# A decoder block on one core: its first steps rebuilt, the scan one tile behind, four buffers deep

## The chip, the core and the metric

The kernel runs on one core of a Trainium2 chip, in one launch. The metric is device time in microseconds, the median of three runs. The core's engines are TensorE (PE, with its weight loads as PEld), VectorE (DVE), ScalarE (ACT), GpSimd (POOL), and SyncE (SP), which here only issues DMAs. Each works off its own list of instructions in the order in which they are written; a semaphore holds one back until another engine or a DMA has come far enough.

## What is computed

Three sublayers, each followed by a residual sum and a layer norm, on x of 4 x 256 x 256 (batch, sequence, width):

```python
x = layernorm(x + attention(x))                 # 16 heads of 128, 4 kv groups, causal
x = layernorm(x + selective_scan(ctx, gate=x))  # d_inner 256, 16 states, conv of 4 taps
x = layernorm(x + ffn(x))                       # relu MLP + top-2 routing weight * expert
# selective scan, per channel d and state n, over the 256 positions:
#   u = silu(conv(ctx @ in_w) + conv_b);  dt = softplus(dt_w @ (xproj @ u)[0:8] + dt_b)
#   h = h * exp(dt * A[d, n]) + dt * u * B[n];  y[d] = sum_n h * C[n] + D[d] * u
#   output = y * silu(x)
```

## The kernel before

**The steps.** A loop of 17 steps (`STEPS`) runs over the 16 attention units (4 batches x 4 groups). In step s, PE computes the scores of unit s, the q/k/v of unit s+1 (three parts through one PSUM bank, `w_ps`), and the transposes, the product with v and the output projection of unit s-1. The q/k/v products use a split of x and of the weights into two f16 halves (`xT_hi`, `xT_lo`, `wqkv_hi`, `wqkv_lo`), since three f16 products are cheaper than one in f32. POOL makes the high halves of the weights (`wq_high`) and DVE the low ones (`wq_low`), per group of 768 columns. Unit 0 is computed in f32.

In each step ACT does eight exponentials (`top_exp`, `bottom_exp`), copies q, k/v and the transposes out of PSUM, and copies the head outputs (`copy_out`). DVE does the row maxima (`row_max`) and inverts the sums (`invert_sums`); POOL multiplies the rows by them (`scale_rows`, eight instructions a unit, which PE's transposes of the next step wait for). `scores_top(i)` waits until k and v of its unit are copied and all exponentials of unit i-1 are done (`exp_done`).

**The scan.** 32 tiles (4 batches x 8 pairs of states) of 128 x 1024 elements run beside the attention, two a step: step s takes tiles 2s-2 and 2s-1. A tile is four exponentials on ACT (`scan_decay`), then on DVE the drive (`drive_in`), the scan itself (`scan`) and the product with C (`times_c`), then a DMA issued by POOL that adds the tile to the sum (`accumulate`; `acc_done` counts them, each waits for the landing of the one before). After the eighth tile of a batch a further DMA folds the two halves of the sum, which `gate` on DVE needs; PE's `gated_transposes` wait for the gate. Buffers `decay`, `drive` and `h_st` hold two tiles each, in the space of `wqkv_f`, so a tile's exponentials wait for the scan two tiles earlier, and a tile's scan for the landing of the sum two tiles earlier.

**Ahead of the scan.** The input projection and the convolution (`first_tap` on ACT, three `conv_taps` each on DVE) come in two chunks of two batches, c = 0 and 1. Then per chunk: `conv_silu`, `x_proj` on PE, `xdbl_copy`, `dt_proj` on PE, `dt_copy`, `soft_exp`, `soft_log`, then `series`, `small_of`, `softplus` and `dt_u` on DVE. Silu and the exponentials lie in two tables of ACT; a switch is an ACT_TABLE_LOAD. Chunk 0 goes through before and in step 0; the Silu of chunk 1 stands in step 1 between two table loads.

**The end.** After step 16 DVE adds the projection of the last batch (`add_projection`), POOL works out its norm (`norm_scale`), and DVE adds up the last sum (`fold_last`) and gates; PE, ACT and DVE then do the last batch's FFN in small pieces.

## Time and profile before

| what | us |
|---|---|
| median of 3 runs (lowest, highest) | 318.43 (318.03, 318.98) |
| the profiled execution's own time | 318.98 |
| its span in the trace | 317.0 |
| start of PE's step 0, 1, 2, 3 | 16.37, 31.05, 53.94, 71.61 |
| start of PE's step 4, 5, 6, 7 | 88.69, 103.08, 117.48, 134.56 |
| start of PE's step 15 | 265.17 |

The span runs from the first instruction to the last; 1.98 us of the execution's own time lie around it. A step of PE starts with the matmul that writes the causal mask (L388). In a row of the timeline the first number is the start, the second the duration in us, then engine, line, operation, what is written and read, and the count; a bracket gives the idle time of the engine just before and what ended it. Rows with a count join instructions that follow one another.

### The profile page before, as it was taken

How to read it: one execution, taken by the hardware profiler on the slowest of the kernel's cores; microseconds unless marked ns; L12 is line 12 of the kernel's file. 1: busy time of each engine (PE TensorE's matmuls, PEld its weight loads, DVE VectorE, ACT ScalarE, POOL GpSimd, SP SyncE). 2: the span in 40 equal slices, each digit the busy share in tenths (PEclk: the TensorE clock that was granted, in tenths of full speed). 3: DMA queues.
4: the chain of work that ended last, by engine and by line, in shares of the span. 5: the costliest groups of instructions: out<-in, count | busy, mean ns of one | idle time of the engine just before them, and what ended most of it. 6: DMA issues, size and time to landing. Idle time of an engine off the chain costs nothing. (4 is left out here: it accounts for less than half of the span.)

```text
span 317.0 us, 5401 instructions
## 1 busy us (share of the span) xinstructions
PE 288.0 (91%) x1864; PEld 244.8 (77%) x1864; DVE 252.3 (80%) x323; ACT 227.5 (72%) x645; POOL 146.9 (46%) x182
## 2 busy tenths in 40 slices
PE   3996975999999998999999999999999999799594
PEld 3654844888789896888898889898888988577373
DVE  0394698977669999998765997995839979995776
ACT  2498567968885887788866699697857896944453
POOL 2264509862922949757453262755531718112100
PEclk9999897899999999999999999999999999989989
DMA  7988402585754262576585353556781544354211
GB/s 244 363 279 226 183 0 78 180 180 137 192 108 98 103 152 81 124 180 150 123 203 124 88 145 68 166 101 167 159 206 34 163 89 150 66 101 90 42 35 66
DMA packets 19099, 43.15 MB, mean 136 GB/s; under 512 B 3321, under 2 KB 9985, under 8 KB 19073
## 3 DMA queue, kind: packets, MB, share of 16 engines
q0 software_dynamic: 5408, 15.99, 27.8%
q1 hardware_dynamic: 13664, 26.82, 25.3%
q8 instruction: 15, 0.25, 0.3%
q14 instruction: 12, 0.09, 0.1%
HBM read 25.64 MB, written 1.18 MB: 85 GB/s over the span
## 5 line engine op out<-in xcount | busy, mean ns | idle before, releaser
L1300 POOL TENSOR_SCALAR e_sb<-e_sb,rsum 128x128 f32<-128x128 f32 x120 | 100.1, 851 | 40.6 <-DVE rsum L948 40.6
L976 DVE TENSOR_TENSOR_SCAN wqkv_f<-wqkv_f 128x1024 f32<-128x1024 f32 x32 | 73.8, 2306 | 5.8 <-DMA y_sb<-wqkv_f 4.5
L442 PE MATMUL proj_ps<-wp_f,o_sb 128*128 128x256 f32 x256 | 61.6, 384 | 0.4 <-ACT o_sb L696 0.4
L1290 POOL DMA_DIRECT2D y_sb<-wqkv_f x27 | 23.0, 851 | 74.9 <-DVE wqkv_f L985 35.9
L712 ACT ACTIVATE wqkv_f<-dt,a_mat 128x255 f32<-128x255 f32 x128 | 54.1, 498 | 4.8 <-DVE wqkv_f L1167 2.4
L944 DVE TENSOR_REDUCE negmax<-s_ps 128x2 f32<-128x512 f32 (+1 forms) x48 | 31.5, 682 | 28.9 <-PE s_ps L391 27.7
L442 PEld LDWEIGHTS proj_ps<-wp_f,o_sb 128*128 128x128 f32 x256 | 46.9, 193 | 6.2 <-ACT o_sb L696 0.8
L428 PE MATMUL o_ps<-pt_sb,kv_sb 128*128 128x256 f32 x128 | 39.8, 393 | 4.8 <-ACT pt_sb L690 4.6
L326 PE MATMUL w_ps<-xT_hi,wqkv_hi 128*128 128x256 f16 x150 | 41.0, 273 | 0.6 <-ACT q_sb L659 0.6
L696 ACT ACTIVATE o_sb<-o_ps 128x512 f32<-128x512 f32 x32 | 19.0, 595 | 30.8 <-PE o_ps L429 30.8
L327 PE MATMUL w_ps<-xT_lo,wqkv_hi 128*128 128x256 f16 x150 | 40.9, 273 | 0.0
L328 PE MATMUL w_ps<-xT_hi,wqkv_lo 128*128 128x256 f16 x150 | 40.9, 273 | 0.0
L968 DVE TENSOR_TENSOR wqkv_f<-du,b_row 128x1024 f32<-128x1024 f32 x32 | 39.4, 1230 | 0.0
L690 ACT ACTIVATE pt_sb<-pt_ps 128x384 f32<-128x384 f32 x64 | 31.4, 490 | 6.5 <-PE pt_ps L416 6.4
L985 DVE TENSOR_TENSOR wqkv_f<-wqkv_f,c_row 128x1024 f32<-128x1024 f32 x28 | 34.6, 1236 | 0.9
L416 PE MATMUL pt_ps<-ident,e_sb 128*128 128x128 f32 x192 | 31.7, 274 | 2.7 <-POOL e_sb L1300 1.5
L401 PE MATMUL s_ps<-kv_sb,q_sb 128*128 128x256 f32 x128 | 33.5, 393 | 0.0
L681 ACT ACTIVATE e_sb<-s_ps,negmax 128x256 f32<-128x256 f32 x64 | 30.3, 494 | 0.0
L416 PEld LDWEIGHTS pt_ps<-ident,e_sb 128*128 128x128 f32 x192 | 22.8, 141 | 7.2 <-issue 2.3
L429 PEld LDWEIGHTS o_ps<-pt_sb,kv_sb 128*128 128x128 f32 x128 | 24.9, 195 | 3.5
L676 ACT ACTIVATE e_sb<-s_ps,negmax 128x128 f32<-128x128 f32 x64 | 22.5, 362 | 7.0 <-DVE negmax L944 6.9
L401 PEld LDWEIGHTS s_ps<-kv_sb,q_sb 128*128 128x128 f32 x128 | 23.0, 200 | 4.2 <-issue 0.3
(193 smaller groups left out, 517.2 us busy)
## 6 DMA issues: line engine op xcount, KB each, us to landing
y_sb<-wqkv_f POOLq DMA_DIRECT2D x27, 512.0 KB, 4.8
b_row<-bc_rows SPq DMA_DIRECT2D x16, 512.0 KB, 4.2
c_row<-bc_rows SPq DMA_DIRECT2D x16, 512.0 KB, 4.5
wp_f<-in_wpT SPq DMA_DIRECT2D x1, 2048.0 KB, 12.9
wqkv_f<-in_wqkvT SPq DMA_DIRECT2D x1, 1536.0 KB, 7.5
resid<-in_x SPq DMA_DIRECT2D x1, 1024.0 KB, 5.2
y_sb<-u POOLq DMA_DIRECT2D x4, 256.0 KB, 3.7
wqkv_f<-in_wqkvT SPq DMA_DIRECT2D x1, 768.0 KB, 6.7
```

Of the source, the lines that this page charges most:

```text
L326: pe.matmul(o, lh, rh, start=k == 0, stop=False)
L327: pe.matmul(o, lh, rl, start=False, stop=False)
L328: m = pe.matmul(o, ll, rh, start=False, stop=k == n - 1)
L401: m = pe.matmul(o[:, n, :], q_sb[:, q0:q0 + P], kv_sb[:, i % 3, 0:S], start=False, stop=True, skip_group_check=True)
L416: m = pe.transpose(pt_ps[:, n * P:(n + 1) * P], e_sb[:, i % 2, h, n * P:(n + 1) * P], ident[:])
L428: pe.matmul(o, kv_sb[:, i % 3, S:S + D], p_t[:, 0:S], start=True, stop=False, skip_group_check=True)
L442: m = pe.matmul(proj_ps[:, a * HID:(a + 1) * HID], o_sb[:, h, a * P:(a + 1) * P], wp_f[:, g * QPG + h, :], start=g == h == a == 0, stop=g ...
L712: e = act.activation(decay[:, t % 2, at + 1:at + S], dt[:, j, b * S + 1:(b + 1) * S], ACT.Exp, scale=a_mat[:, j, 2 * m + n:2 * m + n + 1])
L968: dve.tensor_tensor(four(drive[:, t % 2, :]), du[:, :, tokens(b)].unsqueeze(1).broadcast_to((P, 2, DT, S)), rows.unsqueeze(2).broadcast_to ...
L976: dve.tensor_tensor_scan(h_st[:, t % 2, :], decay[:, t % 2, :], drive[:, t % 2, :], 0.0, ALU.mult, ALU.add).then_inc(scan_done, 1)
L985: dve.tensor_tensor(h if m else y_sb[:, b % 2, :, :, :], h, rows.unsqueeze(2).broadcast_to((P, 2, DT, S)), ALU.mult).then_inc(hc_done, 1)
L1300: pool.tensor_scalar(e, e, rsum[:, i % 2, 2 * h + n:2 * h + n + 1], 1.0, ALU.mult, ALU.mult).then_inc(e_scaled, 1)
```

## The change

1. POOL gets a function `split_first`: it scales, rounds and subtracts the weights of group 1 in four instructions, where it made the high half in one and DVE the low half in one. The other groups follow as before, and DVE's `wq_low` of all three stands after the row maxima of step 0.
2. DVE does the twelve `conv_taps` in one piece, ahead of step 0's row maxima.
3. ACT does `xdbl_copy(0)`, `q_copy(1, 0)`, the Silu of chunk 1 and `q_copy(1, 1)` ahead of the one table load, then the exponentials of unit 0 with `kv_copy(1)` between them, and only then `dt_copy`, `soft_exp` and, in step 1, `soft_log`. Two table loads go.
4. The scan runs a tile behind: step 1 takes tile 0, steps 2 to 7 tiles 2s-3 and 2s-2, step 8 three tiles (13, 14, 15), later steps as before. In step s the exponentials of its second tile stand at the top and those of the next step's first tile in the middle.
5. `decay` gets space of its own and four buffers; `h_st` has four in the space of `wqkv_f`; `drive` keeps two. The waits reach back four tiles. The last sums go into `resid` in place of `res3`.
6. On DVE `invert_sums` stands right after the first tile's `times_c`. On POOL the fold is a step of its own after `scale_rows` of steps 5, 9 and 13; the low half of the rest of x (`x_low`) stands after `scale_rows(1)`, `skip(0)` after `scale_rows(2)`. In step 3 ACT does `kv_copy` and `pt_copy(j, 3)` ahead of `soft_exp(1)` and `soft_log(1)`.

```diff
+FIRST_TILES = ([], [0], [1, 2], [3, 4], [5, 6], [7, 8], [9, 10], [11, 12], [13, 14, 15])
+def scan_tiles(s):
+    return FIRST_TILES[s] if s < len(FIRST_TILES) else [2 * s - 2, 2 * s - 1]
+def decay_tiles(s, place):
+    tiles = scan_tiles(s)
+    if s == 1:
+        return {"middle": [0], "end": [1]}.get(place, [])
+    if place == "top":
+        return tiles[1:2]
+    return tiles[2:] + scan_tiles(s + 1)[:1] if place == "middle" and 0 < s < LAST else []
...
-                if t >= 2:
-                    act.wait_ge(scan_done, t - 1)
+                if t >= RING:
+                    act.wait_ge(scan_done, t - RING + 1)
...
             conv_silu(0)
+            xdbl_copy(0)
+            q_copy(1, 0)
+            conv_silu(1)
+            q_copy(1, 1)
             act.preload_act_table_set("natural_log_exp_and_others")
...
-                if t >= 3 and (t - 2) % TPB:
-                    dve.wait_ge(acc_done, 16 * sums_upto(t - 2))
+                if t >= RING and (t - RING) % TPB:
+                    dve.wait_ge(acc_done, 16 * sums_upto(t - RING))
...
-                if m == TPB - 1:
-                    pool.wait_ge(acc_done, 16 * sums_upto(t))
-                    pool.dma_start(y_sb[:, b % 2, 0, :, :], y_sb[:, b % 2, 1, :, :], accum_op=ALU.add).then_inc(acc_done, 16)
+            def fold_halves(b):
+                pool.wait_ge(acc_done, 16 * (SUMS * (b + 1) - 1))
+                pool.dma_start(y_sb[:, b % 2, 0, :, :], y_sb[:, b % 2, 1, :, :], accum_op=ALU.add).then_inc(acc_done, 16)
...
+            def split_first():
+                w = slice(GW, 2 * GW)
+                pool.wait_ge(wq_loaded[1], 16)
+                pool.tensor_scalar(wqkv_f[:, :, w], wqkv_f[:, :, w], W_SCALE, 1.0, ALU.mult, ALU.mult).then_inc(wq1_scaled, 1)
+                pool.wait_ge(wq1_scaled, 1)
+                pool.tensor_scalar(wqkv_hi[:, :, w], wqkv_f[:, :, w], 1.0, 1.0, ALU.mult, ALU.mult).then_inc(wq_hi_done, 1)
+                pool.wait_ge(wq_hi_done, 1)
+                for kk in range(KT):
+                    pool.tensor_tensor(wqkv_lo[:, kk, w], wqkv_f[:, kk, w], wqkv_hi[:, kk, w],
+                                       ALU.subtract).then_inc(wq1_lo_done, 1)
...
                 if 0 < s < NG - 1:
                     scale_rows(s)
+                if s in (5, 9, 13):
+                    fold_halves((s - 5) // NKV)
                 if s == 1:
+                    x_low()
+                if s == 2:
                     skip(0)
-                if s:
-                    accumulate(2 * s - 1)
+                for t in scan_tiles(s)[1:]:
+                    accumulate(t)
```

The order of ACT's instructions at the start of the kernel, before, from the Silus of chunk 0 on (`a_mat` is the scan's A, `sp` and `du` take `dt_copy`):

```order
L670 ACTIVATE u<-dt,cb 128x512 x2
L820 ACT_TABLE_LOAD
L821 ACTIVATE a_mat<-a_mat 128x32
L676 ACTIVATE e_sb,esum<-s_ps,negmax 128x128 x4
L681 ACTIVATE e_sb,esum<-s_ps,negmax 128x256 x2
L718 ACTIVATE xdbl<-t_ps 40x512
L659 ACTIVATE q_sb<-w_ps 128x512
L723 ACTIVATE sp<-pt_ps,dtb 128x512
L724 ACTIVATE du<-pt_ps,dtb 128x512
```

The same place on ACT now:

```order
L696 ACTIVATE u<-dt,cb 128x512 x2
L743 ACTIVATE xdbl<-t_ps 40x512
L685 ACTIVATE q_sb<-w_ps 128x512
L696 ACTIVATE u<-dt,cb 128x512 x2
L685 ACTIVATE q_sb<-w_ps 128x512
L849 ACT_TABLE_LOAD
L850 ACTIVATE a_mat<-a_mat 128x32
L702 ACTIVATE e_sb,esum<-s_ps,negmax 128x128 x4
L691 ACTIVATE kv_sb<-w_ps 128x512
L707 ACTIVATE e_sb,esum<-s_ps,negmax 128x256 x4
L748 ACTIVATE sp<-pt_ps,dtb 128x512
L749 ACTIVATE du<-pt_ps,dtb 128x512
```

The copies, the second pair of Silus and k/v now stand ahead of the last exponentials, and everything of the softplus behind them.

ACT in step 1, before, from `q_copy(2, 1)` on (`decay` is called `wqkv_f` here):

```order
L659 ACTIVATE q_sb<-w_ps 128x512
L857 ACT_TABLE_LOAD
L670 ACTIVATE u<-dt,cb 128x512 x2
L859 ACT_TABLE_LOAD
L690 ACTIVATE pt_sb<-pt_ps 128x384
L696 ACTIVATE o_sb<-o_ps 128x512
L712 ACTIVATE wqkv_f<-dt,a_mat 128x255 x8
L718 ACTIVATE xdbl<-t_ps 40x512
L665 ACTIVATE kv_sb<-w_ps 128x512
L690 ACTIVATE pt_sb<-pt_ps 128x384
```

The same place now:

```order
L685 ACTIVATE q_sb<-w_ps 128x512
L716 ACTIVATE pt_sb<-pt_ps 128x384
L722 ACTIVATE o_sb<-o_ps 128x512
L737 ACTIVATE decay<-dt,a_mat 128x255 x4
L743 ACTIVATE xdbl<-t_ps 40x512
L691 ACTIVATE kv_sb<-w_ps 128x512
L716 ACTIVATE pt_sb<-pt_ps 128x384
L737 ACTIVATE decay<-dt,a_mat 128x255 x4
L722 ACTIVATE o_sb<-o_ps 128x512
```

Both table loads and the Silus have left, and the second tile's four exponentials stand behind k/v and the last copy of the transposes.

POOL around the first fold, before: the last sum of batch 0 and the fold, then the scaling of unit 5 (first of its eight):

```order
L1290 DMA y_sb<-wqkv_f 128x1024
L1293 DMA y_sb<-y_sb 128x512
L1300 TENSOR_SCALAR e_sb<-e_sb,rsum 128x128
L1300 TENSOR_SCALAR e_sb<-e_sb,rsum 128x256
```

POOL there now, from the last of unit 5's eight on:

```order
L1323 TENSOR_SCALAR e_sb<-e_sb,rsum 128x256
L1316 DMA y_sb<-y_sb 128x512
L1369 TENSOR_SCALAR u<-u,d_col 128x512 x2
L1312 DMA y_sb<-wqkv_f 128x1024
```

The fold has moved from ahead of unit 5's eight scalings to behind them.

## Rows read from the trace of the kernel before

**Rows 1.** The page, part 1: busy time, share of the span, instructions

```profile
PE 288.0 (91%) x1864; PEld 244.8 (77%) x1864; DVE 252.3 (80%) x323; ACT 227.5 (72%) x645; POOL 146.9 (46%) x182
```

**Rows 2.** Windows: us, busy us of each engine (instructions), granted clock, DMA

```profile
31.00:34.40 3.40, 3.35 (x13) 3.02 (x14) 0.69 (x1) 0.27 (x2) 3.32 (x4) 0.50 1.00 323
...
53.90:58.20 4.30, 4.30 (x17) 3.56 (x15) 4.16 (x4) 3.71 (x9) 4.30 (x3) 0.50 0.89 277
...
153.00:170.00 17.00, 17.00 (x117) 15.15 (x116) 11.51 (x11) 10.61 (x34) 8.49 (x12) 1.00 0.61 140
```

**Rows 3.** Timeline of PE, steps 0 to 2

```profile
19.52 1.91 PE L454 MATMUL t_ps<-u,xp_w 128*40 128x512 f32 x4
...
31.05 0.61 PE L388 MATMUL s_ps<-mask_b,ident_b 128*128 128x512 bf16 x1 [2.31 <-ACT kv_sb L665]
...
43.14 1.91 PE L454 MATMUL t_ps<-u,xp_w 128*40 128x512 f32 x4 [2.35 <-ACT u L670]
...
52.51 1.22 PE L428 MATMUL o_ps<-pt_sb,kv_sb 128*128 128x256 f32 x2 [3.31 <-ACT pt_sb L690]
...
53.94 0.63 PE L388 MATMUL s_ps<-mask_b,ident_b 128*128 128x512 bf16 x1
```

**Rows 4.** Timeline of ACT, steps 0 and 1

```profile
20.43 0.37 ACT L676 ACTIVATE e_sb<-s_ps,negmax 128x128 f32<-128x128 f32 x1 [0.41 <-DVE negmax L944]
...
21.81 0.48 ACT L681 ACTIVATE e_sb<-s_ps,negmax 128x256 f32<-128x256 f32 x1
...
24.52 0.69 ACT L723 ACTIVATE sp<-pt_ps,dtb 128x512 f32<-128x512 f32 x1 [0.73 <-PE pt_ps L462]
...
28.37 1.06 ACT L728 ACTIVATE sp<-sp 128x1024 f32<-128x1024 f32 x1
...
30.42 0.58 ACT L665 ACTIVATE kv_sb<-w_ps 128x512 f32<-128x512 f32 x1
...
41.76 1.33 ACT L670 ACTIVATE u<-dt,cb 128x512 f32<-128x512 f32 x2
...
43.11 1.28 ACT L859 ACT_TABLE_LOAD   x1
...
47.82 3.30 ACT L712 ACTIVATE wqkv_f<-dt,a_mat 128x255 f32<-128x255 f32 x8 [2.44 <-DVE wqkv_f L1167]
```

**Rows 5.** Timeline of DVE, steps 0 and 1

```profile
13.02 2.31 DVE L937 SCALAR_TENSOR_TENSOR dt<-pt_ps,cw,dt 128x510 f32<-128x510 f32 x3 [7.59 <-ACT dt L646]
...
44.10 3.42 DVE L925 SCALAR_TENSOR_TENSOR wqkv_lo<-wqkv_f,wqkv_hi 128x1536 f16<-128x1536 f32 x2
```

**Rows 6.** Timeline of POOL, steps 0 to 2

```profile
10.68 1.48 POOL L1276 TENSOR_SCALAR wqkv_hi<-wqkv_f 128x1536 f16<-128x1536 f32 x1 [8.16 <-DMA wqkv_f<-in_wqkvT]
...
32.66 3.24 POOL L1327 TENSOR_TENSOR xT_lo<-xT_f,xT_hi 128x768 f16<-128x768 f32 x2
...
47.85 12.16 POOL L1300 TENSOR_SCALAR e_sb<-e_sb,rsum 128x128 f32<-128x128 f32 x8 [11.95 <-DVE rsum L948]
```

**Rows 7.** Timeline of PE, end of step 3

```profile
87.93 0.70 PE L428 MATMUL o_ps<-pt_sb,kv_sb 128*128 128x256 f32 x2 [1.26 <-ACT pt_sb L690]
```

**Rows 8.** Timeline of POOL in steps 5 and 6

```profile
117.38 10.11 POOL L1300 TENSOR_SCALAR e_sb<-e_sb,rsum 128x128 f32<-128x128 f32 x8
```

**Rows 9.** Line L1293, the folds: us from issue to landing

```profile
DMA to landing us min/median/max: 3.2/3.2/3.2
```

**Rows 10.** Timeline of PE, the first gated transposes, in step 6

```profile
131.09 0.60 PE L473 MATMUL t_ps<-ident,sp 128*128 128x128 f32 x4
```

**Rows 11.** Timeline of DVE, the end

```profile
290.65 2.29 DVE L976 TENSOR_TENSOR_SCAN wqkv_f<-wqkv_f 128x1024 f32<-128x1024 f32 x1 [3.43 <-DMA y_sb<-wqkv_f]
...
294.85 0.68 DVE L1035 TENSOR_TENSOR resid<-proj_ps,resid 128x512 f32<-128x512 f32 x1
```

**Rows 12.** Timeline of PE, the last projection

```profile
291.65 1.98 PE L442 MATMUL proj_ps<-wp_f,o_sb 128*128 128x256 f32 x8
```

**Rows 13.** Timeline of POOL, the end

```profile
291.06 0.84 POOL L1290 DMA_DIRECT2D y_sb<-wqkv_f  x1 [4.18 <-DMA y_sb<-wqkv_f]
```

More of the change, by code:

```diff
@@ L825, in _ @@
                 more = s + 1 < NG
-                if s == 2:
-                    scan_decay(2)
-                if s > 1 and 2 * s - 1 < TILES:
-                    scan_decay(2 * s - 1)
+                for t in decay_tiles(s, "top"):
+                    scan_decay(t)
                 if i < NG:
@@ L837, in _ @@
                     bottom_exp(i, 1)
-                if s == 0:
-                    xdbl_copy(0)
-                if more:
+                if more and s:
                     q_copy(s + 1, 0)
-                if s == 0:
-                    dt_copy(0, 0)
                 if i < NG:
@@ L849, in _ @@
                 phases(tail_at(ACT_TAIL, s, "0"))
-                if more:
+                if more and s:
                     q_copy(s + 1, 1)
                 if s == 0:
+                    dt_copy(0, 0)
                     dt_copy(1, 0)
-                    soft_exp(0)
-                    soft_log(0)
-                if s == 1:
-                    act.preload_act_table(ACT.Silu)
-                    conv_silu(1)
-                    act.preload_act_table_set("natural_log_exp_and_others")
                 if j >= 0:
@@ L864, in _ @@
                 phases(tail_at(ACT_TAIL, s, "a"))
-                if s == 1:
-                    scan_decay(0)
-                    scan_decay(1)
-                if s > 1 and 2 * s < TILES:
-                    scan_decay(2 * s)
+                for t in decay_tiles(s, "middle"):
+                    scan_decay(t)
                 if s == 1:
@@ L873, in _ @@
                     dt_copy(s - 2, 1)
+                if more and s:
+                    kv_copy(s + 1)
+                if s == 0:
+                    soft_exp(0)
+                if j >= 0:
+                    pt_copy(j, 3)
                 if s == 3:
@@ L876, in _ @@
                     soft_log(1)
-                if more:
-                    kv_copy(s + 1)
-                if j >= 0:
-                    pt_copy(j, 3)
+                for t in decay_tiles(s, "end"):
+                    scan_decay(t)
                 phases(tail_at(ACT_TAIL, s, "b"))
@@ L1139, in _ @@
             dve.tensor_tensor(xT_lo[:, :, 0:S], xT_f[:, :, 0:S], xT_hi[:, :, 0:S], ALU.subtract).then_inc(x_lo_done, 1)
-            conv_taps(0, 0)
-            conv_taps(0, 1)
-            wq_low(1)
+            for c in range(2):
+                conv_taps(c, 0)
+                conv_taps(c, 1)
             for s in range(STEPS):
                 i, j = s, s - 1
-                t0, t1 = 2 * s - 2, 2 * s - 1
+                t0, rest = (scan_tiles(s) or [None])[0], scan_tiles(s)[1:]
                 if i < NG:
@@ L1154, in _ @@
                 if s == 0:
-                    conv_taps(1, 0)
-                    conv_taps(1, 1)
-                    wq_low(2)
+                    for g in LOW_ORDER:
+                        wq_low(g)
+                    dve.wait_ge(wq_lo_done, len(LOW_ORDER))
+                    dve.wait_ge(wq1_lo_done, KT)
+                    dve.memset(decay[:].rearrange("p m (c l) -> p (m c) l", l=S)[:, :, 0:1], 0.0).then_inc(zero_done, 1)
                 if s == 1:
@@ L1189, in _ @@
                     times_c(t0)
-                    drive_in(t1)
-                if s:
-                    scan(t1)
-                    times_c(t1)
+                for t in rest:
+                    if t != rest[0]:
+                        drive_in(t)
+                    scan(t)
+                    times_c(t)
                 phases(tail_at(DVE_TAIL, s, "b"))
```

59 lines of the change are left out of this document (32 added, 27 removed).

## The prediction

> **What bounds the kernel now.** First the page's busy times: PE is at work for 91% of the span, DVE 80%, ACT 72%, POOL 46% [rows 1]. An average doesn't say where the other 9% lie, so next the windows. In a middle stretch, of step 8, PE is busy for 17.00 of 17 us at granted clock 1.00 [rows 2]: there nothing but PE counts, and a step costs its matmuls. In the beginning it is otherwise. The timeline of PE shows three idle times that all end with ACT: 2.31 us ahead of step 1's scores (ended by the copy of k and v), 2.35 ahead of x_proj of chunk 1 (the Silus), 3.31 ahead of the last product with v in step 1 (the copy of a transpose) [rows 3]. Two of them are followed by stretches at clock 0.50, the lower of the two levels (1.2 GHz for 2.4): 3.4 us from 31.0 on and 4.30 us in step 2 from 53.9 on, PE being busy in both all through [rows 2]. Step 1 lasts 22.9 us and step 2 17.7 (starts in the table). So the question is when ACT lets PE begin each of steps 1 and 2. At the end there is a second place: DVE's last scan waits 3.43 us for the landing of a sum [rows 11].
>
> **Start of step 1: no gain.** I lay ACT's new order out with its old durations. x_proj of chunk 0 ends at 21.43 [rows 3]. `xdbl_copy` then takes 0.5, and q's first copy follows at 22.9, when its matmuls are done. The Silus of chunk 1 need twelve conv taps: DVE's four groups of 2.31 less overlap, from 13.02 [rows 5], end at 22.0, so they are no wait. Silus 1.33 [rows 4]: 24.7. PE meanwhile does `dt_proj`, and q's second half, so that copy ends at about 25.95. Table 1.28, `a_mat` 0.2, four top exponentials (0.37 each, overlapping: 1.4): 28.8. k/v copy 0.5, four bottom ones (0.48 each, overlapping: 1.8) [rows 4]: 31.1. `scores_top(1)` waits for these, so it starts at 31.2, where it started at 31.05 [rows 3]. The softplus work (four halves of `dt_copy` at 0.69 less overlap, 2.3, and two of 1.06 [rows 4]) leaves this path, but Silus, table and a later begin take its place. PE's idle time grows from 2.3 to about 3.5 and I take the clock behind it as before. POOL's four split instructions start at 10.7, where the first high half was made in 1.48; two such and two subtractions of 1.62 are 6.2 us [rows 6]. Their end, 17, is well ahead of PE's need at 21.4.
>
> **Inside step 1: 5.8 us.** The softplus work now runs from 31.1 to 34.5, so the exponentials of unit 1 begin 0.4 later than before, and `soft_log`, behind the first copy of a transpose, holds the rest of ACT up by 1.0. PE's second q part starts at 39.35 and ends at 40.8. From here the path is PE's own: transposes 0.35 and a product with v 0.65 (41.7), x_proj without its wait of 2.35 (43.5), k/v's part 1.35 (44.85), transposes 0.35, product 0.65, projection 1.75, product 0.65: 48.2. Step 2 then starts at 48.15 for 53.94 [rows 3]. ACT has to keep up: `dt` is ready at 43.1 (DVE's seven softplus instructions as before, 6.5 us behind the row maxima), four decays are half of the eight's 3.30 [rows 4], 44.8, then xdbl, k/v and the transposes' copy to 46.3; PE wants that copy at 47.6. Margin 1.3 us. Gone from this chain are four decays (1.7), two table loads (2.56) and the Silus (1.33), and DVE's two `wq_low` of 3.42 [rows 5], behind which stood the memset that the decays waited 2.44 for [rows 4]. The `wq_low`s now lie in DVE's wait of step 0; without that cover they would cost 3.4 again.
>
> **Step 2 at full clock: 2.15 us.** No idle time over 1 us is left behind step 1's start, so the stretch of 4.30 us at 0.50, in which PE was busy throughout [rows 2], should run at full clock and take 2.15. It doesn't come back wholly if something other than PE's rate sets a part of the step: bound 1.
>
> **Step 3: 1.26 us.** PE waits 1.26 for a copy [rows 7] that on ACT stands behind `soft_exp(1)` and `soft_log(1)`; now it stands ahead of them. They run in ACT's next wait.
>
> **Step 6: minus 1.05 us.** The fold goes behind `scale_rows(5)`. That doesn't start sooner: POOL's in-order list now has the sum of tile 6 and then that of tile 7 in front of it, and the second waits for the landing of the first, as the fold did. So POOL is done at 117.38 + 10.11 = 127.5 [rows 8] on the old clock, the fold lands 3.2 later [rows 9], 130.7, and the gate's two products (0.7 each) end at 132.1. PE's gated transposes began at 131.09 without waiting [rows 10], so they come 1.0 to 1.1 late. Bounds: 0, if POOL's scalings gain from the earlier `invert_sums`, and 2.2, if `x2` of the next step is late again. Batches 1 and 2 have a whole step between fold and gate.
>
> **The end: 1.2 us.** With four buffers the last scan doesn't wait [rows 11]. DVE is then free before PE: `add_projection` waits for the last projection, at 291.65 + 1.98 = 293.63 [rows 12], instead of starting at 294.85 [rows 11]. Of 3.43 us only 1.2 come back. The next limit is near: the last sum, issued at 291.06 [rows 13], lands at about 295.8, and `fold_last` would want it at 297.1.
>
> **Edits at nothing.** The third tile in step 8 costs DVE 4.8 us, in a step in which it is busy for 11.51 of 17 us; ACT, busy for 10.61 [rows 2], gets one tile's exponentials more (1.7), ahead of two copies that PE wants over 2 us later. Ring buffers, `resid` for `res3` and the later loads of B and C (still a step ahead) change no wait of PE. Bound: 0 to 1 us together.
>
> **POOL, the weak place.** `scale_rows(1)` takes 12.16 us for eight instructions [rows 6], since DVE runs scans and products without a gap; the two of `x_low` took 3.24 alone [rows 6] and now stand behind it, ahead of the sum of tile 1 and `scale_rows(2)`. At the mean of 1.52 an instruction POOL goes from 44.2 to 56.4, `x_low` to 61 or at most 64, when DVE idles between its steps, and PE wants `x_low` and the first head of unit 2 at 67: nothing lost. The Trainium skill, page SBUF — State Buffer, section Who interferes with whom, has it that a VectorE instruction with two SBUF inputs and a GpSimd instruction that reads SBUF exclude each other for a whole instruction, the first to start winning. The rows agree as far as they go (1.52 here for an instruction of at most 256 columns, 1.48 for one of 1536 [rows 6]), and by that rule `x_low` either waits for DVE's gap, which is the 64 above, or holds DVE up by 1.6 once; the sum stays.
>
> **Sum.** 5.8 + 2.15 + 1.26 + 1.2 - 1.05 = 9.4 us. The profiled execution: span 317.0 - 9.4 = 307.6, time 318.98 - 9.4 = 309.6. It lay 0.55 over the median, so the median should go from 318.43 to 309.0.
>
> **Rivals.**
> A, more than that: the clock behind step 1's start is no longer halved where PE is busy (half of 3.4: 1.7), and step 6's gate isn't late (1.05). For it: the idle time itself may now hold the slow stretch. 309.0 - 2.8 = 306.2. Chance 0.15.
> B, POOL's or ACT's backlog eats a part: ACT's margin of 1.3 in step 1 is missed, or `x_low` and `scale_rows(2)` hold PE for 2 to 4 us in step 3. Against it the margins above; for it, that they are sums of many small terms. 311 to 313. Chance 0.22.
> C, the gain doesn't reach the end: steps 1 and 2 shrink, but DVE or the chain of sums sets the later steps, so that only the end's 1.2 and 1 or 2 more remain. Against it: PE busy 17.00 of 17 [rows 2]. About 316. Chance 0.07.
> D, the other side: slower by POOL alone. If each of its instructions beside DVE took 2.5 us, as behind a scan and not 1.52, `scale_rows(1)` would end at 64, `x_low` (two of 1.62 + 2.5) at 72.5 and the first head of unit 2 at 78, 11 us after PE wants it: 309.0 + 11 = 320. It decides from a mean of about 2.4 on. Against it: the scans are a third of DVE's instructions, and the mean in the very same work is 1.52. Chance 0.06.
> The forecast keeps 0.50.
>
> **How the numbers follow.** The forecast's own terms give 306.5 to 311 (its bounds: step 6 0 to 2.2, step 8 to 1, clock one stretch of 1.7 either way). The range takes in A and B: 304.5 to 314, leaving out C, D and some of B and A's far ends, about 0.2. About 0.3% is what a measurement of this kernel can tell from no change, 1 us. Faster by more: forecast, A, B and most of C, 0.91; within: 0.03 (the rest of C, a mild D); slower: 0.06.
>
> **What would show it.** In the changed profile: step 1's first mask matmul at 31 +- 0.5 with an idle time of 3.5 before it; no idle time over 1 us in the rest of step 1; step 2's at 48.2; clock 1.00 in step 2; no wait at the end of step 3; a wait of PE of about 1 us for the gate in step 6; no wait of the last scan, the last norm's chain starting when PE's last projection ends. The prediction is wrong if step 2 starts after 50, if PE waits for POOL in step 3, or if any step from 8 on lasts over 1 us longer than before.

## The result, and the profile after

| what | before | after |
|---|---|---|
| median of eight runs on one chip, us (lowest, highest) | 318.44 (317.77, 319.93) | 316.1 (312.35, 318.05) |
| ratio of the times, 95% interval | | 0.9889 (0.9852, 0.9925) |
| profiled execution: time, span, mean granted clock | 318.98, 317.0, 0.973 | 316.02, 314.1, 0.965 |

The forecast was 309.0 us, with a range from 304.5 to 314. The median lies outside that range. The kernel became faster by 1.1% in the ratio, which is 3.5 us, where 3% was forecast; the medians of the table lie 2.3 us apart. The ratio leaves out the changed kernel's execution of 318.05 us, which was in the chip's slower state. Against the profiled execution before, 9.4 us were to go, and 2.9 us went.

The starts of PE's steps, read as before from the matmuls of the mask, tell where:

| stretch | before, us | after, us | gained | predicted |
|---|---|---|---|---|
| start of step 0 | 16.37 | 15.53 | 0.84 | 0 |
| step 0 | 14.68 | 14.97 | -0.29 | 0 |
| step 1 | 22.89 | 18.21 | 4.68 | 5.8 |
| step 2 | 17.67 | 15.55 | 2.12 | 2.15 |
| step 3 | 17.08 | 15.55 | 1.53 | 1.26 |
| steps 4 and 5 | 28.79 | 28.79 | 0.00 | 0 |
| **step 6** | 17.08 | 24.09 | **-7.01** | **-1.05** |
| step 7 | 16.74 | 15.72 | 1.02 | 0 |
| steps 8 to 14 | 113.87 | 114.41 | -0.54 | 0 |
| from step 15's start to the end | 51.83 | 51.28 | 0.55 | 1.2 |

At the start of step 6 the changed kernel was 8.9 us ahead (108.60 for 117.48). One step took back 7.0 of it, and the next returned 1.0.

First the beginning. The windows of the changed kernel (us, busy us of each engine with instructions, granted clock, DMA share, GB/s), beside [rows 2]:

```profile
30.50:36.10 5.60, 5.60 (x19) 4.63 (x20) 1.47 (x3) 4.62 (x13) 4.69 (x9) 0.50 0.53 208
...
48.70:53.00 4.30, 4.30 (x33) 3.81 (x31) 4.11 (x5) 4.09 (x15) 4.30 (x7) 1.00 0.00 0
126.80:131.60 4.80, 4.79 (x15) 4.07 (x16) 4.67 (x4) 0.00 (x0) 4.80 (x3) 0.50 0.59 113
```

Step 2's 4.3 us at clock 0.50 are at 1.00 now, with 33 matmuls in them where there were 17. Step 1's stretch is longer than it was (5.6 us of PE's work for 3.4), and there is a new one from 126.8 on. The timeline of PE in step 1, beside [rows 3], shows how it got there:

```profile
30.50 0.59 PE L414 MATMUL s_ps<-mask_b,ident_b 128*128 128x512 bf16 x1 [3.55 <-ACT e_sb L707]
...
42.16 1.91 PE L480 MATMUL t_ps<-u,xp_w 128*40 128x512 f32 x4
...
48.71 0.38 PE L414 MATMUL s_ps<-mask_b,ident_b 128*128 128x512 bf16 x1
```

The idle time ahead of the scores is 3.55 us (3.5 predicted), x_proj of chunk 1 waits for nothing, and step 2 starts at 48.71 (48.15 predicted). ACT's timeline, beside [rows 4], has the predicted order of Silus, q's second copy and table; the softplus work follows the last exponential, from 30.20 on.

```profile
22.53 1.32 ACT L696 ACTIVATE u<-dt,cb 128x512 f32<-128x512 f32 x2
24.51 0.60 ACT L685 ACTIVATE q_sb<-w_ps 128x512 f32<-128x512 f32 x1 [0.65 <-PE w_ps L352]
25.12 1.28 ACT L849 ACT_TABLE_LOAD   x1
```

POOL's split of group 1, beside [rows 6], ends at 18.07 (17 predicted), and PE's first product with group 1 starts at 20.52:

```profile
14.81 3.26 POOL L1344 TENSOR_TENSOR wqkv_lo<-wqkv_f,wqkv_hi 128x768 f16<-128x768 f32 x2
```

Now step 6. PE, where [rows 10] had no idle time:

```profile
113.67 0.55 PE L442 MATMUL pt_ps<-ident,e_sb 128*128 128x128 f32 x3 [1.85 <-POOL e_sb L1323]
...
126.81 1.11 PE L499 MATMUL t_ps<-ident,sp 128*128 128x128 f32 x4 [4.46 <-DVE sp L1039]
...
129.00 3.20 PE L468 MATMUL proj_ps<-wp_f,o_sb 128*128 128x256 f32 x8
```

It waits 4.46 us for the gate (`gate` on DVE), and behind that wait it works at half clock: the eight products of the projection take 3.20 us, 1.89 elsewhere in the step. PE is busy all through 4.8 us at 0.50, which costs 2.4. Together with 0.3 more of the wait for the scaled exponentials (1.85, before 1.52) that is 7.2 us, for 7.0 lost. DVE was waiting too, for the fold:

```profile
125.29 0.69 DVE L1036 TENSOR_TENSOR sp<-sp,resid 128x512 f32<-128x512 f32 x1 [5.49 <-DMA y_sb<-y_sb]
126.02 0.74 DVE L1039 TENSOR_TENSOR sp<-y_sb,sp 128x512 f32<-128x512 f32 x1
```

POOL, beside [rows 8]: the sums of tiles 6 and 7, the scalings of unit 5, the fold.

```profile
102.89 0.85 POOL L1312 DMA_DIRECT2D y_sb<-wqkv_f  x1
111.15 0.84 POOL L1312 DMA_DIRECT2D y_sb<-wqkv_f  x1 [7.41 <-DMA y_sb<-wqkv_f]
111.73 8.29 POOL L1323 TENSOR_SCALAR e_sb<-e_sb,rsum 128x128 f32<-128x128 f32 x8
119.98 0.84 POOL L1316 DMA_DIRECT2D y_sb<-y_sb  x1
```

Tile 6's sum needs 8.26 us, from its issue at 102.89 to the next issue at 111.15, and the scalings stand behind it. In the kernel before, the sum at this place (tile 7's) needed 5.11:

```profile
111.69 0.86 POOL L1290 DMA_DIRECT2D y_sb<-wqkv_f  x1
116.80 0.83 POOL L1293 DMA_DIRECT2D y_sb<-y_sb  x1 [4.24 <-DMA y_sb<-wqkv_f]
```

Both were issued at the same point, 5.7 and 5.8 us ahead of step 6's start. The fold of the changed kernel, issued at 119.98, has landed when DVE goes on at 125.29, 5.3 us later; before it took 3.2 [rows 9]. In the changed kernel tile 6's sum and the fold each have one of SP's loads close ahead:

```profile
102.62 0.32 SPq L310 DMA_DIRECT2D c_row<-bc_rows  x1
...
119.71 0.32 SPq L310 DMA_DIRECT2D c_row<-bc_rows  x1
```

Each is 512 KB and was issued 0.27 us before POOL's transfer. In the kernel before, the load of C came 5 us behind the fold (121.84 and 116.80), and the nearest load ahead of the fold, of B, 2.4 us before it (114.43).

The end, beside [rows 11] and [rows 12]:

```profile
291.26 0.69 DVE L1058 TENSOR_TENSOR resid<-proj_ps,resid 128x512 f32<-128x512 f32 x1 [2.14 <-PE proj_ps L468]
```

```profile
289.24 1.98 PE L468 MATMUL proj_ps<-wp_f,o_sb 128*128 128x256 f32 x8
...
301.32 1.06 PE L619 MATMUL s_ps<-wqkv_hi 128*128 128x512 f16 x2
302.18 0.45 PE L639 MATMUL pt_ps<-ident,sp 128*128 128x128 f32 x2
```

DVE's addition now waits for the last projection, as predicted, and starts 28.44 us into step 15 and not 29.68: 1.24 gained. But 0.6 of it goes behind that: PE at half clock is still at products when DVE's `x2` is ready at 301.54, and its transposes start at 302.18.

### The profile page after: what moved, and what is told of

Same layout as the page of the kernel before. It is cut to its first block and busy times, and to the rows that moved or that the text cites. A ratio compares the mean times of both kernels' runs of the same rounds, so it can differ in the third digit from the quotient of the medians.

```text
span 314.1 us, 5402 instructions
## 1 busy us (share of the span) xinstructions
PE 287.5 (92%) x1864; PEld 244.6 (78%) x1864; DVE 254.7 (81%) x322; ACT 224.1 (71%) x643; POOL 154.5 (49%) x185
## 5 line engine op out<-in xcount | busy, mean ns | idle before, releaser
L1323 POOL TENSOR_SCALAR e_sb<-e_sb,rsum 128x128 f32<-128x128 f32 x120 | 103.5, 1057 | 19.2 <-DVE rsum L971 19.2
L999 DVE TENSOR_TENSOR_SCAN wqkv_f<-decay,wqkv_f 128x1024 f32<-128x1024 f32 x32 | 76.1, 2379 | 1.7 <-ACT decay L737 0.2
L468 PE MATMUL proj_ps<-wp_f,o_sb 128*128 128x256 f32 x256 | 63.6, 393 | 0.4 <-ACT o_sb L722 0.4
L737 ACT ACTIVATE decay<-dt,a_mat 128x255 f32<-128x255 f32 x128 | 54.0, 499 | 0.8 <-DVE dt L1155 0.8
L468 PEld LDWEIGHTS proj_ps<-wp_f,o_sb 128*128 128x128 f32 x256 | 48.3, 199 | 6.7 <-ACT o_sb L722 0.8
L454 PE MATMUL o_ps<-pt_sb,kv_sb 128*128 128x256 f32 x128 | 39.0, 386 | 0.2 <-ACT o_sb L722 0.2
L1008 DVE TENSOR_TENSOR wqkv_f<-wqkv_f,c_row 128x1024 f32<-128x1024 f32 x28 | 36.5, 1305 | 0.9
L685 ACT ACTIVATE q_sb<-w_ps 128x512 f32<-128x512 f32 x30 | 18.2, 606 | 12.1 <-PE w_ps L352 12.1
```

Of the source, the lines that this page charges most:

```text
L454: pe.matmul(o, kv_sb[:, i % 3, S:S + D], p_t[:, 0:S], start=True, stop=False, skip_group_check=True)
L468: m = pe.matmul(proj_ps[:, a * HID:(a + 1) * HID], o_sb[:, h, a * P:(a + 1) * P], wp_f[:, g * QPG + h, :], start=g == h == a == 0, stop=g ...
L737: e = act.activation(decay[:, t % RING, at + 1:at + S], dt[:, j, b * S + 1:(b + 1) * S], ACT.Exp, scale=a_mat[:, j, 2 * m + n:2 * m + n + 1])
L999: dve.tensor_tensor_scan(h_st[:, t % RING, :], decay[:, t % RING, :], drive[:, t % 2, :], 0.0, ALU.mult, ALU.add).then_inc(scan_done, 1)
L1008: dve.tensor_tensor(h if m else y_sb[:, b % 2, :, :, :], h, rows.unsqueeze(2).broadcast_to((P, 2, DT, S)), ALU.mult).then_inc(hc_done, 1)
L1323: pool.tensor_scalar(e, e, rsum[:, i % 2, 2 * h + n:2 * h + n + 1], 1.0, ALU.mult, ALU.mult).then_inc(e_scaled, 1)
```

## The experiments

The theory after the result (F): the fold reaches the gate 4.46 us late because POOL's chain of sums, scalings and fold runs late against the steps since the scan lags a tile, and because SP's loads lengthen the landings; behind the idle time PE's clock is at half for 4.8 us. Rivals: the half clock would have fallen somewhere else anyway (C, another one than the prediction's rival C), or DVE or the chain of sums sets the later steps, so that they take back what step 6 gains (L). In the expectations the kernels go by their labels: e4 is the fold in the middle of the scalings, e8 the one with fourteen idle products, e9 the one with the Silus put back. Each ratio is against the kernel before on the same chip, with its 95% interval.

**DVE adds the halves.** No fold transfer at all; one more DVE addition in the gate.

```diff
-SUMS = TPB + 1
+SUMS = TPB
...
-                if s in (5, 9, 13):
-                    fold_halves((s - 5) // NKV)
...
+                    dve.tensor_tensor(y0, y0, y1, ALU.add).then_inc(fold_done, 1)
```

> The changed kernel, but the two halves of a batch's sum are added by DVE inside the gate (one product-sized add of 0.7 us) and not by a DMA that POOL issues. Theory F (the fold comes too late in step 6: PE waits 4.46 us for the gate, and the slow clock behind it costs another 2.4): both vanish, step 6 lasts about 17.3 us instead of 24.1, the time falls from 316.1 to about 309.5. Rival C (the slow clock falls somewhere in any case, the fold only decides where): the 4.46 goes, a slow stretch comes elsewhere, about 312. Rival L (DVE or the chain of sums sets the later steps, the beginning's gain is lost there anyway): step 6 is shorter and steps 7 to 10 longer by as much, the time stays at 315 to 316.

Measured: 312.0 us (308.76 to 313.23), ratio 0.9761 (0.9661 to 0.9862). Step 6 lasts 18.27 us, and the wait for the gate is a quarter of what it was, with no half clock behind it:

```profile
122.74 0.66 PE L499 MATMUL t_ps<-ident,sp 128*128 128x128 f32 x4 [1.00 <-DVE sp L1042]
```

So the late fold is the cause of the long step. The time missed its forecast of 309.5 by 2.5 us and is the number that rival C had, but not for C's reason: from 35.4 us to 270.8 no stretch at half clock appears. DVE's addition took 1.88 us and not 0.7, which covers the 1.00 of the wait that is left. Steps 11 and 14 grew from 16.07 and 14.97 in the changed kernel to 16.66 and 15.52; whether DVE's additional work does that was not tried. Step 7 lasts 16.66 where it had 15.72. That much, 0.9, L has right: what is gained in step 6 is in part lost in step 7.

**Only the clock.** Eighteen products nobody reads, ahead of the gated transposes.

```diff
+                if b == 0:
+                    pe.wait_ge(dt_out, 4)
+                    for _ in range(18):
+                        pe.matmul(t_ps, wqkv_hi[:, 0, 0:P], wqkv_hi[:, 1, 0:512], start=True, stop=True)
                 pe.wait_ge(gated_ready, b + 1)
```

> The changed kernel with 18 idle matmuls of 128 x 512 (about 0.22 us each, 4 us in all, into a bank that the gated transposes overwrite) on PE ahead of the first gated transposes, so that PE works while it waits for the gate. The wait itself stays. Theory F: the clock stays at 1.00 through step 6, the 2.4 us of half speed come back, step 6 lasts 21.7 instead of 24.1, the time is about 313.7. Rival C: no change of step 6 beyond 0.5 or a slow stretch elsewhere, 316. Rival L: 315 to 316.

Measured: 313.17 us (312.43 to 313.47), ratio 0.9819 (0.9752 to 0.9886). The timeline of PE:

```profile
122.25 4.05 PE L495 MATMUL t_ps<-wqkv_hi 128*128 128x512 f16 x18
126.48 0.66 PE L503 MATMUL t_ps<-ident,sp 128*128 128x128 f32 x4 [0.19 <-DVE sp L1043]
```

The gate's transposes start 17.8 us into the step (18.2 in the changed kernel), but the four take 0.66 and not 1.11, and step 6 lasts 21.35 for 24.09. Of these 2.7 us 2.4 are the clock and 0.35 a shorter wait for the exponentials (1.50); what is left over the 17.08 of before, 4.3, is the lateness. C falls: no other stretch at half clock appeared in its place in this one profile (of the changed kernel's others, those in step 1 and at the very end are here too, and the one at 275 us is not). Step 7 takes 0.9 of the 2.7 back (16.66 for 15.72).

**The fold in the middle of the scalings** (the fold inside, e4).

```diff
                 for h in range(QPG):
+                    if i == 5 and h == 2:
+                        fold_halves(0)
...
-                if s in (5, 9, 13):
+                if s in (9, 13):
```

> The changed kernel with the first fold between the fourth and the fifth of unit 5's eight scalings on POOL, not behind the eighth. Theory F: it is issued at 116 instead of 120 and lands at 119 to 121, the gate ends by 122.5, PE waits at most 0.5 us for it, clock 1.00, step 6 about 17.5 us, the time about 310. The other half of the scalings comes 1 us later, which may cost PE 0 to 1 us. Rival C: 312. Rival L: 315 to 316.

Measured: 309.15 us (308.89 to 309.69), ratio 0.9699 (0.9633 to 0.9764); run again unchanged beside later experiments 308.53 us (306.89 to 310.75), ratio 0.9691 (0.9641 to 0.974). PE's waits in step 6, and POOL:

```profile
111.39 0.55 PE L442 MATMUL pt_ps<-ident,e_sb 128*128 128x128 f32 x3 [1.50 <-POOL e_sb L1325]
117.89 0.55 PE L442 MATMUL pt_ps<-ident,e_sb 128*128 128x128 f32 x3 [0.62 <-POOL e_sb L1325]
121.45 0.66 PE L499 MATMUL t_ps<-ident,sp 128*128 128x128 f32 x4 [0.70 <-DVE sp L1039]
```

```profile
108.08 0.84 POOL L1312 DMA_DIRECT2D y_sb<-wqkv_f  x1 [6.28 <-DMA y_sb<-wqkv_f]
108.67 4.43 POOL L1325 TENSOR_SCALAR e_sb<-e_sb,rsum 128x128 f32<-128x128 f32 x4
113.04 0.84 POOL L1316 DMA_DIRECT2D y_sb<-y_sb  x1
```

```profile
118.46 2.16 DVE L1036 TENSOR_TENSOR sp<-sp,resid 128x512 f32<-128x512 f32 x1 [0.83 <-DMA y_sb<-y_sb]
```

The fold was issued 6.4 us into step 6 and not 11.4. Its landing is as slow as it was, 5.3 us: here it has a load of B 0.26 us ahead (112.78). The gain comes from the earlier issue alone.

One POOL instruction moved up by four, and the time is at the forecast's 309. Not all of it is the fold. Of the 7.1 us between this profile's span and the changed kernel's, step 6 has 5.8 (18.31 for 24.09) and step 10 0.5, and step 7 took 0.9 back (16.64 for 15.72); but 1.7 lie in step 1 (16.47 for 18.21), which the edit doesn't touch, and where this execution had no stretch at half clock. Beside the kernel before, steps 7 to 14 kept their lengths (16.64, 17.85, 16.12, 14.97, 16.05, 17.85, 16.13, 14.96), so L falls but for the 0.9 of step 7.

**The load behind the fold.** SP issues load 6 of C only when the fold has landed.

```diff
                     sp.wait_ge(hc_done, 2 * (k - 2) + 2)
+                if k == 6:
+                    sp.wait_ge(acc_done, 16 * SUMS)
```

> The changed kernel, but the load of C's rows that SP issues 0.3 us ahead of the first fold waits until that fold has landed. If the fold's 5.2 us from issue to landing (3.2 in all three of the kernel before) come from sharing the DMA engines with that load, it lands in 3.2 and PE's wait for the gate falls from 4.46 to about 2.4; the slow stretch may go with it: 311.5 to 314. If the landing is long for another reason (POOL busy with its next instruction, DVE), it stays at about 5.2 and the time at 316.

Measured: 312.14 us (310.98 to 317.31), ratio 0.9778 (0.9698 to 0.9858). POOL's fold, and DVE, which waits for its landing:

```profile
119.67 0.84 POOL L1318 DMA_DIRECT2D y_sb<-y_sb  x1
```

```profile
123.05 0.69 DVE L1038 TENSOR_TENSOR sp<-sp,resid 128x512 f32<-128x512 f32 x1 [3.57 <-DMA y_sb<-y_sb]
```

DVE goes on 3.4 us behind the issue, where it was 5.3: with the load out of the way the fold lands as fast as it did before. PE waits 2.20 for the gate, as expected, and no half clock follows. So of the 4.46 about 2 are the load. The load ahead of tile 6's sum was left in place, and that sum took 7.0 us to the next issue.

**The fold late in the kernel before.** The one part of the change that the prediction charged with 1.05, alone. `fold_halves` is the function of the change.

```diff
-                if m == TPB - 1:
-                    pool.wait_ge(acc_done, 16 * sums_upto(t))
-                    pool.dma_start(y_sb[:, b % 2, 0, :, :], y_sb[:, b % 2, 1, :, :], accum_op=ALU.add).then_inc(acc_done, 16)
...
                     scale_rows(s)
+                if s in (5, 9, 13):
+                    fold_halves((s - 5) // NKV)
```

> The kernel before, with one thing of the change: POOL issues each fold behind the eight scalings of unit 5, 9 or 13. The prediction's own working of this edit took 1.05 us off for it. Theory P (the fold's place alone makes the gate late): PE waits 1 to 3 us for the gated transposes in step 6, the time goes from 319 to 320 or 321. Theory L (it takes the scan's lag too): before, the sum of tile 7 is issued at 111.69 and the scalings don't wait for its landing when the fold isn't between, so they begin near 112.5 instead of 117.4, end near 122.6, the fold lands at 126 to 128 and the gate is there at 129.4 at the latest, ahead of PE's 131.1. No wait for the gate, and PE's 1.52 for the scaled exponentials ahead of it may go: 317.5 to 319.

Measured: 319.72 us (318.75 to 321.05), ratio 1.0039 (1.0012 to 1.0065). POOL:

```profile
110.80 0.86 POOL L1290 DMA_DIRECT2D y_sb<-wqkv_f  x1
113.72 10.20 POOL L1301 TENSOR_SCALAR e_sb<-e_sb,rsum 128x128 f32<-128x128 f32 x8 [2.06 <-DVE rsum L948]
123.87 0.82 POOL L1294 DMA_DIRECT2D y_sb<-y_sb  x1
```

```profile
130.27 0.60 PE L473 MATMUL t_ps<-ident,sp 128*128 128x128 f32 x4
```

The time lies between the two ranges expected, so the rows decide. PE doesn't wait for the gate: step 6 starts at 116.58 and lasts 17.17 us, as before. The scalings begin when DVE has the sums (113.72), not when a sum has landed. The fold's place alone is harmless there; it takes more of the change. By the order of POOL's rows that is the lag of a tile, which puts tile 7's sum ahead of the scalings of unit 5 instead of behind those of unit 4. What makes this kernel 0.4% slower was not followed: its profile has step 7 longer (18.19 for 16.74) and step 2 shorter by as much (16.23 for 17.67, with 3.4 us at half clock instead of 6.9).

**The third tile early.**

```diff
-FIRST_TILES = ([], [0], [1, 2], [3, 4], [5, 6], [7, 8], [9, 10], [11, 12], [13, 14, 15])
+FIRST_TILES = ([], [0], [1, 2], [3, 4, 5])
```

> The changed kernel with the scan's third tile in step 3 and not in step 8 (tiles of steps 1, 2, 3: [0], [1, 2], [3, 4, 5], then two a step as before). Theory F (tile 7 comes a step late and everything behind it on POOL with it): the sum of tile 7 is issued before step 5's scalings are due, the scalings of unit 5 don't wait for a landing, the fold is issued by 116 and the gate doesn't stop PE: step 6 lasts 16 to 17 us where it lasted 24.1. Against it stands DVE: step 3 gets 4.8 us more of it and step 2 and 3 are the fullest; bound 0 to 3 us of waits of PE in steps 3 and 4. Theory F gives 308 to 311; if DVE's overload is the larger (over 4 us), 313 or more.

Measured: 316.22 us (315.15 to 318.99), ratio 0.9951 (0.9918 to 0.9985). Neither theory. Step 6 lasts 16.02 and has no wait for the gate, and DVE's load cost only 0.9 in step 3 (16.48). But step 5 lasts 23.46 us, 9.1 more than in the changed kernel, and PE came so much later to step 6 that a fold 4.5 us late would not have stopped it. So this run doesn't show that the lag made the fold late; the evidence for that is the previous one, with the order of POOL's rows. PE and POOL:

```profile
104.58 0.90 PE L442 MATMUL pt_ps<-ident,e_sb 128*128 128x128 f32 x3 [6.21 <-POOL e_sb L1323]
```

```profile
91.31 1.20 POOL L1308 DMA_DIRECT2D y_sb<-u  x1 [4.78 <-DMA y_sb<-wqkv_f]
95.39 0.89 POOL L1312 DMA_DIRECT2D y_sb<-wqkv_f  x1 [2.88 <-DMA y_sb<-u]
100.87 0.83 POOL L1312 DMA_DIRECT2D y_sb<-wqkv_f  x1 [4.59 <-DMA y_sb<-wqkv_f]
101.45 5.48 POOL L1323 TENSOR_SCALAR e_sb<-e_sb,rsum 128x128 f32<-128x128 f32 x8
```

Three transfers (the first of them, from `u`, starts the next batch's sum), each waiting for the landing of the one before, stand ahead of unit 4's scalings. It is the same fault a step earlier: a wait for a landing, and PE's data queued behind it.

**Two loads moved, with the fold inside.** In the kernel with the fold inside, loads 5 and 6 of C wait for tile 6's sum and for the fold. The loads of B stay where they are.

```diff
+                if k in (5, 6):
+                    sp.wait_ge(acc_done, 16 * (sums_upto(6) if k == 5 else SUMS))
```

> The changed kernel with the fold between the fourth and fifth scaling of unit 5 (as in e4), and SP's loads of c_row 5 and 6 behind the landings of tile 6's sum and of the first fold. Theory: the 512 KB load issued just ahead of a sum or fold lengthens its landing (7.1 us for tile 6's sum in e4, others 5.3). Then tile 6's sum lands in 5.2, the scalings of unit 5 begin 1.9 earlier, and PE's waits in step 6 of 1.50, 0.62 and 0.70 shrink to about 1 in all: step 6 from 18.3 to 16.5, 307.4 us. If the long landing comes from something else (the steps' own traffic), it stays 309.2 with step 6 at 18.3.

Measured: 311.03 us (309.51 to 313.02), ratio 0.9776 (0.9739 to 0.9812): no gain over the fold inside alone. Its profile has the 6.9 us at half clock in step 1 (18.17 for 16.47), and step 6 as long as there (18.39 for 18.31). POOL:

```profile
107.48 0.84 POOL L1314 DMA_DIRECT2D y_sb<-wqkv_f  x1 [4.21 <-DMA y_sb<-wqkv_f]
108.06 6.55 POOL L1327 TENSOR_SCALAR e_sb<-e_sb,rsum 128x128 f32<-128x128 f32 x4
114.56 0.84 POOL L1318 DMA_DIRECT2D y_sb<-y_sb  x1
```

Half came as expected: tile 6's sum, issued at 102.41, let the next be issued after 5.1 us and not 7.1, and the scalings began 2 us earlier against the step. But the four ahead of the fold took 6.5 us instead of 4.4 and ended at the same point of the step, 20.8 us behind step 5's start: DVE's scan (2.28 us) and its product of `du` run beside the earlier begin, and beside the later one only the scan's last microsecond. PE waited as long (1.56 for the exponentials; 1.05 for the gate, where the fold inside had 0.62 and 0.70). The fold itself was not helped: a load of B was issued 0.26 us ahead of it (114.30), as in the kernel with the fold inside, and it landed in 5.0 us. The Trainium skill, page SBUF — State Buffer, section Who interferes with whom, has the pair of ports that VectorE and GpSimd share as an exclusive lock; the rows here agree with it, though no run took DVE's work away to show it.

**The end undone**, on top of the fold inside.

```diff
-                    dve.wait_ge(acc_done, 16 * sums_upto(t - RING))
+                    dve.wait_ge(acc_done, 16 * sums_upto(t - (2 if t == TILES - 1 else RING)))
```

> The kernel of e4 with the last scan waiting again for the landing of the sum two tiles back, as the kernel before did: only the end's part of the change is undone. The prediction gave this part 1.2 us; the changed kernel's profile shows 0.55 from step 15's start to the end of the span. If 1.2 holds: 310.4. If 0.6: 309.8. If the end is hidden by PE at half clock: 309.2.

Measured: 312.12 us (309.63 to 312.84), ratio 0.9775 (0.9732 to 0.9818), beside 311.03 for its neighbour in the same runs. In the profile the last scan has its wait again:

```profile
281.32 2.29 DVE L999 TENSOR_TENSOR_SCAN wqkv_f<-decay,wqkv_f 128x1024 f32<-128x1024 f32 x1 [3.69 <-DMA y_sb<-wqkv_f]
```

The gated transposes start 35.76 us into step 15 and not 34.33, and the end comes 52.19 us into it and not 51.45: of 1.4 us at the gate 0.7 reach the end. That is 0.7 for the prediction's 1.2; the medians, with intervals of 1.4 us on either side, can't tell the two apart, and the base ran in other sets.

**The Silus put back**, on top of the fold inside.

```diff
             q_copy(1, 0)
-            conv_silu(1)
             q_copy(1, 1)
...
+                if s == 1:
+                    act.preload_act_table(ACT.Silu)
+                    conv_silu(1)
+                    act.preload_act_table_set("natural_log_exp_and_others")
```

> The kernel of e4 with one part of the beginning undone: the Silus of chunk 1 stand in step 1 again, between two table loads. The prediction put 1.33 + 2.56 = 3.9 us of ACT on the path of step 1 for them, and 1.33 off step 1's start. So step 1 starts at 28.9 instead of 30.3, PE waits again for u ahead of x_proj of chunk 1 (2.35 before) and for what stands behind it on ACT, and step 2 starts 2 to 4 us later than e4's 46.8; with a stretch at half clock behind the wait another 1.7. 311.5 to 315. Rival: ACT has slack in step 1 since the decays left, the Silus cost PE only their wait less the earlier start, 1 us: 310 to 310.5.

Measured: 312.3 us (311.62 to 314.03), ratio 0.9808 (0.9761 to 0.9855), 3.8 us over its base in the same runs. Step 1 lasts 20.50 us, with the old wait back:

```profile
44.04 1.91 PE L480 MATMUL t_ps<-u,xp_w 128*40 128x512 f32 x4 [2.27 <-ACT u L696]
```

Its step 1 is 3.6 us longer than its base's (16.87). Against the two-loads run, which has the same half-clock stretch in step 1 (6.8 us) and needs 18.17, that is 2.3 us: the wait. Step 1 was expected to start 1.33 earlier. It did not: it starts at 30.09, 14.96 us behind step 0, for 14.97 in the base. ACT there:

```profile
21.64 0.60 ACT L685 ACTIVATE q_sb<-w_ps 128x512 f32<-128x512 f32 x1 [0.82 <-PE w_ps L352]
24.11 0.60 ACT L685 ACTIVATE q_sb<-w_ps 128x512 f32<-128x512 f32 x1 [1.87 <-PE w_ps L352]
```

It waits for q's second half with or without the Silus. In the changed kernel they fill that wait and cost nothing.

**Keeping the clock up ahead of step 1**, with fourteen idle products and then with seven, on top of the fold inside.

```diff
                     pe.wait_ge(w_free, w_unit(i, 2) + 1)
+                    if i == 1:
+                        pe.wait_ge(conv_done, 12)
+                        for _ in range(14):
+                            pe.matmul(o_ps, wqkv_hi[:, 0, GW:GW + P], wqkv_hi[:, 1, GW:GW + 512], start=True, stop=True)
                     pe.wait_ge(exp_done, QPG * i)
```

> The kernel of e4 with fourteen products that nobody reads (128x512, into the bank that the first product with v writes) ahead of step 1's scores, where PE waits 3.5 us for ACT. Theory: what makes step 1 last 16.5, 16.9 or 18.2 us from one execution to the next is only a stretch at half clock that starts between 28.7 and 31.5, behind those 3.5 idle us; with PE at work there it isn't granted, step 1 lasts 16.5 in every execution, and the median falls from 309.6 to 308.5 to 309. If the clock there follows something else, step 1 has its stretch as before and the median stays within 0.5 of e4's repeat.

> The kernel of e8 with seven idle products instead of fourteen. In e8 they could begin only at 28.40, when k and v of unit 1 had been copied, took 3.0 us and ended 1.1 us after the exponentials that the scores wait for, so that step 1 started at 31.4 instead of 30.3, though without a stretch at half clock. Seven take 1.5 us, to 29.9. Theory: step 1 starts at 30.3 and, if two idle times of under 1.7 and 0.4 us leave the clock at full speed, lasts 15.5: step 2 at 45.9, 0.9 earlier than in e4 at its best and 1.4 us on an average over executions, 307.5 to 308.3. If seven are too few to hold the clock, step 1 lasts 16.5 to 18.2 as in e4: 308.5 to 309.5.

Measured: fourteen 309.22 us (307.01 to 311.72), ratio 0.9688 (0.9628 to 0.9748); seven 309.76 us (308.28 to 310.83), ratio 0.9728 (0.9671 to 0.9785). Both had the clock at 1.00 all through step 1, and neither won. As proof that the products hold the clock this is thin: of nine profiles with the same beginning and no such products, two had no half clock in step 1 either. The timeline of PE with fourteen, and with seven:

```profile
28.40 3.19 PE L413 MATMUL o_ps<-wqkv_hi 128*128 128x512 f16 x14 [1.63 <-ACT kv_sb L695]
31.43 0.38 PE L418 MATMUL s_ps<-mask_b,ident_b 128*128 128x512 bf16 x1
```

```profile
28.25 1.69 PE L413 MATMUL o_ps<-wqkv_hi 128*128 128x512 f16 x7 [1.63 <-ACT kv_sb L695]
...
35.34 0.52 PE L446 MATMUL pt_ps<-ident,e_sb 128*128 128x128 f32 x3 [0.40 <-ACT pt_sb L720]
37.59 0.28 PE L350 MATMUL w_ps<-xT_hi,wqkv_hi 128*128 128x256 f16 x1 [1.08 <-ACT q_sb L689]
```

Fourteen push the scores back by 1.1 us, and step 1 then lasts 15.51. With seven, step 1 begins at 30.07, but at full clock PE runs into ACT (0.40 and 1.08), and the step needs 16.56 us, as the fold-inside kernel needs 16.47 in an execution without half clock and 16.87 in one with. Counted from step 0, step 2 starts after 31.59 us with fourteen, 31.44 with seven and 31.43 with none: ACT sets step 1 there, and the expected 15.5 of the seven was missed for leaving that out.

**The fold inside again**, the base of the last ones:

> The kernel of e4 again, unchanged, beside e8 and e9 on the same chip. In one set of runs it had 309.15 us and its two variants 311.0 and 312.1 in another, with the same lengths of the steps to 0.1 us but for stretches at half clock. Expected 309 to 311; it is the base for e8 and e9.

Measured, as given above: 308.53 us, beside 309.15 in the first set, 3.1% and 3.0% under the kernel before. The intervals of the idle-product kernels overlap with it. In this profile step 6 lasts 17.36 and PE doesn't wait for the gate; the fold had its load of B 1.0 us ahead and landed in 4.0 us.

## Why the prediction missed

- **Start of step 1, no gain: right.** 30.50 for 31.2, but step 0 started 0.84 earlier in this execution; behind step 0's start it is 14.97 for 14.83. The idle time of 3.5 is there. One term of it was wrong without harm: the Silus stand with 1.33 among what fills ACT's path, and they lie in a wait.
- **Inside step 1, 5.8: right in mechanism; 1.1 us less came.** The wait of 2.35 for u is gone, and putting the Silus back brings 2.27 of it. "I take the clock behind it as before" was the weak term: the stretch at half clock behind the 3.55 us lasted 6.9 us, from 29.2 to 36.1, where it had been 3.4. Why it was longer in this execution is open: the same beginning had 6.9, 3.4 or none from one profile to the next, so part of the 1.1 is chance. With 3.4 us, as the prediction assumed, step 1 takes 16.87 in the fold-inside kernel, for the predicted 16.95 (48.15 less 31.2).
- **Step 2, 2.15: right** (2.12). The half-clock stretch went with the idle time ahead of it.
- **Step 3, 1.26: right** (1.53). PE didn't wait for POOL's `x_low`, so the prediction's rival B did not come to pass.
- **Step 6, minus 1.05, with bounds 0 and 2.2: wrong, and this is the step that failed.** It measured minus 7.0. The prediction had the fold's chain in the right order, with both sums ahead of the scalings, but gave the landings their old durations. Against the start of step 6 it put the scalings' end at 10.0 us (127.5 less 117.48) and the fold's landing at 13.2; they came at 11.4 and 16.7. Tile 6's sum took 8.26 us where the old sum of this place took 5.11, so the scalings began 3.2 late against the step; they took 8.29 instead of 10.11, which gave 1.8 back, and so 1.4 is left. The fold's own landing added 2.1 (5.3 for 3.2). With the 1.05 already charged these make the 4.5 that PE waited. SP's load was in the part on edits ("still a step ahead") as a load that might be late, never as one that would share the DMA engines with the fold. The Trainium skill, page DMA: Bandwidth & Descriptors, section Issuing engines are not separate DMA queues, says that transfers issued from any engine run on the same 16 DMA engines and interleave. The load-behind-the-fold run agrees with it for the fold (5.3 to 3.4 us) and the two-loads run for the sum (7.1 to 5.1). Why the same sum beside the same load took 6.8 us in one profile and 8.3 in another stays open.
- **And the clock behind a wait was priced for the removed waits, but not for the added one.** Gone with step 2's wait were 2.15 us; come with step 6's wait 2.4. The bounds of 0 and 2.2 knew only lateness. In the profiles a wait of 2.20 (load behind the fold) was followed by no half clock, one of 4.46 was.
- **The end, 1.2: the wait went as predicted, half of the gain didn't arrive.** 1.24 at the addition, 0.55 at the end (0.7 in the run that undoes it). PE's products at half clock were the next limit.
- **The number of the prediction's rival C, 316, came out, but not its mechanism.** The gain did reach step 6 in full, and the steps behind took little of it (0.5 in steps 8 to 14, while step 7 gave 1.0); one late transfer ate it.
- **The total.** That the fold inside comes out at 309 is in part luck: of the 10.0 us that its span is shorter than before, 1.0 is an earlier start of step 0 and 0.5 a step 1 without half clock (16.47 for 16.95), neither of them forecast. Step 6 loses 1.2 there, for the 1.05 of the forecast.
